# Two transformer layers with self and cross attention on one core: value steps joined behind the next scores, reciprocals spread by DMA, cross setup behind the first projections

## The diff under test

`TOGETHER["av"]` goes from 2 to 4 and `av` has one time per pair, directly behind that of the next pair's last two score steps. The reciprocals (128 x 8) are transposed once to 8 x 128; ScalarE copies that to `r_row`; SyncE stores it to DRAM (`rc`) and loads it back with two broadcasts over 64 partitions each (`rd`). `spread`, its tile and `ones` are gone. The low part of the norm (`low`) moves in layer 1 from GpSimd to VectorE. All times in the tables are new; among them those of the cross setup at the start, which stood ahead of the first pair.

```diff
 PAIR_TIMES True (layer 0)
-        "sm": (0.312, 6.512),
+        "sm": (-6.343, 2.542),
-        "recip": (21.036,),
-        "spread": (21.037,),
-        "r": (27.805,),
-        "rc": (27.51,),
+        "recip": (13.376,),
+        "r": (10.991,),
+        "rc": (11.053,),
+        "rd": (12.829,),
-        "av": (23.301, 27.962),
-        "o": (34.093,),
+        "av": (20.678,),
+        "o": (25.642,),
...
 ONCE_TIMES
-    ("ctxn",): (-91.844,),
-    ("ctxt", 0): (-249.064,),
-    ("vt", 0): (-185.705, -77.312),
-    ("kt", 0): (-189.408, -57.371),
-    ("vw", 0): (-71.358, -43.621, -18.747, -1.658),
+    ("ctxn",): (0.091,),
+    ("ctxt", 0): (-6.159,),
+    ("vt", 0): (-4.846, -4.046),
+    ("kt", 0): (3.601, 4.268),
+    ("vw", 0): (4.232, 16.709, 33.514, 50.694),
...
-TOGETHER = {"sm": 2, "av": 2}
+TOGETHER = {"sm": 2, "av": 4}
...
+            def spill_recips(g):
+                sp.wait_ge(S["r_made"], at("r_made", "rc", g))
+                sp.dma_start(r_s[g % 2].rearrange("h (t q) -> (h t) q", q=P), r_row[:, :]).then_inc(r_spilled, 16)
+
+            def spread_recips(g):
+
+                sp.wait_ge(r_spilled, 16 * (g + 1))
+                if g:
+                    sp.wait_ge(S["o_made"], at("o_made", "o", g - 1))
+                for head in range(2):
+                    sp.dma_start(r_sb[half(head), :], r_s[g % 2, head:head + 1, :].broadcast_to([DH, N])
+                                 ).then_inc(r_in, 16)
...
 def recip_rows(g)   (TensorE)
-                pe.wait_ge(S["r_in_made"], at("r_in_made", "spread", g))
+                pe.wait_ge(S["recip_made"], at("recip_made", "recip", g))
                 claim("r", g)
-                for t in range(QT):
-                    ins = pe.transpose(pj("r", g)[:, t * P:(t + 1) * P],
-                                       r_in[:, t, :, :].rearrange("p h d -> p (h d)"), ident[:, :])
-                ins.then_inc(S["pj_full"], 1)
+                pe.transpose(pj("r", g)[0:2 * QT, 0:P], recips[:, :, :].rearrange("p h t -> p (h t)"), ident[:, :]
+                             ).then_inc(S["pj_full"], 1)
...
 def keep_recips(g)   (ScalarE)
                 if g:
-                    act.wait_ge(S["o_made"], at("o_made", "o", g - 1))
-                act.copy(r_sb[:, :], pj("r", g)).then_inc(S["r_made"], 1)
+                    act.wait_ge(r_spilled, 16 * g)
+                act.copy(r_row[:, :], pj("r", g)[0:2 * QT, 0:P]).then_inc(S["r_made"], 1)
...
 def norm_low(u, n)   (new on VectorE for layer 1; layer 0 stays on GpSimd)
+                f, hi, lo = (h_f, h_hi, h_lo) if n == 0 else (h2_f, h2_hi, h2_lo)
+                dve.wait_ge(S["h_hi_made"], at("h_hi_made", "high", u, n))
+                dve.tensor_tensor(lo[:, :], f[:, :], hi[:, :].bitcast(F32), ALU.subtract).then_inc(S["hlo_dve"], 1)
...
 def divide(g)   (VectorE)
                 dve.wait_ge(S["av_done"], at("av_done", "av", g, KT - 1))
-                dve.wait_ge(S["r_made"], at("r_made", "rc", g))
+                dve.wait_ge(r_in, 16 * 2 * (g + 1))
```

More of the change, by code:

```diff
@@ L92 @@
     True: {
[L93 to L100, removed]
-        "sm": (0.312, 6.512),
-        "max": (5.859, 6.455, 12.181, 14.856),
-        "exp": (2.732, 2.755, 2.76, 2.888, 10.554, 10.834, 12.021, 12.69),
-        "recip": (21.036,),
-        "spread": (21.037,),
-        "r": (27.805,),
-        "rc": (27.51,),
-        "t": (18.285, 18.847, 19.601, 20.042, 20.219, 20.337, 22.986, 24.863),
@@ L109 @@
-        "tc": (17.01, 17.445, 17.503, 19.383, 19.523, 19.599, 22.646, 25.908),
-        "av": (23.301, 27.962),
-        "o": (34.093,),
+        "q": (-21.152,),
+        "rot_q": (-14.367,),
+        "hi_q": (-14.522,),
+        "lo_q": (-10.635,),
+        "k": (-18.737,),
+        "rot_k": (-13.668,),
+        "hi_k": (-13.04,),
+        "lo_k": (-10.39,),
+        "sm": (-6.343, 2.542),
+        "max": (0.181, 1.845, 5.159, 5.259),
+        "exp": (-5.187, -4.804, -3.486, -3.055, 2.692, 3.166, 3.191, 3.646),
@@ L112 @@
+        "recip": (13.376,),
+        "r": (10.991,),
+        "rc": (11.053,),
+        "t": (4.504, 4.538, 7.148, 7.795, 9.819, 11.025, 11.804, 12.642),
+        "tc": (4.072, 4.764, 6.147, 8.357, 8.808, 11.066, 11.123, 11.452),
+        "av": (20.678,),
+        "o": (25.642,),
+        "rd": (12.829,),
     },
     False: {
[L114 to L130, removed]
+        "q": (-13.018,),
+        "hi_q": (-13.193,),
@@ new lines @@
+        "lo_q": (-6.569,),
+        "k": (-13.46,),
+        "hi_k": (-13.529,),
+        "lo_k": (-6.836,),
+        "sm": (-6.099, 4.801),
+        "max": (2.477, 2.803, 9.385, 9.444),
+        "exp": (-2.495, -1.119, -0.977, -0.436, 5.189, 5.357, 5.534, 5.566),
+        "recip": (11.214,),
+        "r": (10.935,),
+        "rc": (10.66,),
+        "t": (7.697, 8.97, 10.177, 11.083, 11.29, 12.93, 13.302, 13.549),
+        "tc": (6.589, 9.384, 10.549, 10.702, 10.847, 10.934, 13.284, 13.525),
+        "av": (22.31,),
@@ L131 @@
+        "o": (40.704,),
+        "rd": (13.538,),
     },
@@ L134 @@
     True: {
[L135 to L178, removed]
+        "norm0": (-34.795,),
+        "root0": (-33.121, -28.229, -28.133, -27.288),
+        "normalise0": (-27.208,),
+        "turn0": (-23.95,),
+        "shift0": (-20.576,),
@@ new lines @@
+        "high0": (-24.677,),
+        "low0": (-24.492,),
+        "v": (-10.992, -0.723, 7.771, 17.347, 38.993, 51.114, 58.197, 76.293),
+        "bias0": (52.942,),
+        "out": (141.526, 141.606, 141.614, 143.114),
+        "res0": (146.656,),
+        "norm1": (147.613,),
+        "root1": (148.487, 149.827, 153.286, 155.242),
+        "normalise1": (155.757,),
+        "bias1": (193.855,),
+        "turn1": (153.36,),
+        "shift1": (156.353,),
+        "high1": (155.415,),
+        "low1": (156.492,),
@@ new lines @@
+        "load": (130.011,),
+        "cq": (161.672, 162.006, 168.73, 172.721, 178.671, 188.194, 196.552, 196.785),
+        "rot_cq": (167.315, 169.369, 174.486, 175.811, 186.835, 192.797, 203.626, 203.734),
+        "cs": (168.274, 176.838, 194.243, 208.369),
+        "turn_c": (173.847, 185.421, 199.836, 213.488),
+        "cmax": (180.802, 186.109, 205.643, 219.724),
+        "csub": (179.375, 183.265, 207.503, 217.804),
+        "cexp": (179.176, 179.599, 210.34, 213.293),
+        "csum": (188.75, 201.067, 220.386, 221.967),
@@ new lines @@
+        "cnorm": (188.104, 196.698, 220.502, 222.09),
+        "turn_p": (190.18, 212.003, 223.88, 225.591),
+        "cout": (222.36, 222.509, 223.319, 224.46),
+        "res1": (228.614,),
+        "norm2": (228.969,),
+        "root2": (229.331, 233.48, 233.55, 236.243),
+        "normalise2": (237.037,),
+        "bias2": (248.145,),
+        "turn2": (233.652,),
+        "shift2": (239.08,),
+        "high2": (233.65,),
+        "low2": (230.238,),
+        "gate": (238.297, 239.364, 239.761, 251.825),
@@ L179 @@
+        "gelu": (238.925, 239.664, 240.263, 252.632),
+        "fout": (251.951, 252.41, 254.352, 258.551),
+        "res2": (261.92,),
     },
     False: {
[L181 to L223, removed]
+        "norm0": (-34.13,),
+        "root0": (-32.131, -28.546, -28.179, -27.485),
@@ new lines @@
+        "normalise0": (-26.226,),
+        "turn0": (-24.108,),
+        "shift0": (-20.812,),
+        "high0": (-24.957,),
+        "low0": (-14.383,),
+        "v": (-13.004, 0.054, 13.121, 17.696, 32.059, 42.431, 83.512, 85.185),
+        "bias0": (93.962,),
+        "out": (149.972, 151.661, 151.977, 153.21),
+        "res0": (161.484,),
+        "norm1": (161.519,),
+        "root1": (163.569, 165.049, 165.05, 166.24),
+        "normalise1": (168.995,),
+        "bias1": (195.18,),
+        "turn1": (166.704,),
@@ new lines @@
+        "shift1": (173.35,),
+        "high1": (167.818,),
+        "low1": (174.792,),
+        "cs": (174.397, 175.401, 188.705, 189.509),
+        "turn_c": (175.69, 180.614, 191.751, 196.893),
+        "cmax": (177.275, 181.454, 195.479, 202.224),
+        "csub": (140.427, 165.05, 220.355, 223.982),
+        "cexp": (175.344, 179.76, 193.174, 195.395),
+        "csum": (183.27, 183.272, 203.315, 204.071),
+        "cnorm": (167.022, 186.272, 228.97, 230.772),
+        "turn_p": (187.496, 195.178, 206.913, 209.489),
@@ new lines @@
+        "cout": (201.234, 204.736, 206.356, 206.357),
+        "res1": (210.203,),
+        "norm2": (219.882,),
+        "root2": (220.671, 221.032, 222.332, 222.579),
+        "normalise2": (223.578,),
+        "bias2": (260.703,),
+        "turn2": (220.843,),
+        "shift2": (223.898,),
+        "high2": (222.019,),
+        "low2": (230.869,),
+        "gate": (226.865, 229.727, 230.669, 234.178),
+        "gelu": (227.319, 227.902, 228.254, 232.568),
+        "up": (228.96, 234.035, 234.324, 235.642),
@@ L224 @@
+        "hid": (237.336, 240.722, 241.493, 242.469),
+        "fout": (235.816, 239.173, 240.628, 241.498),
+        "res2": (247.174,),
     },
@@ L226 @@
 ONCE_TIMES = {
```

(121 more changed lines are left out.)

## The program it belongs to

```python
def _attn(xq, ctx, wq, wkv, wo, bo):          # layer 0; layer 1 the same without _rope
    q = _heads(xq @ wq)
    k, v = jnp.split(ctx @ wkv, 2, axis=-1)
    q = _rope(q, sq, cq); k = _rope(_heads(k), sk, ck)
    sim = jnp.einsum('bhnd,bhmd->bhnm', q, k) * DH ** (-0.5)
    a = jax.nn.softmax(sim, axis=-1)
    o = jnp.einsum('bhnm,bhmd->bhnd', a, _heads(v))
    o = o.transpose(0, 2, 1, 3).reshape(xq.shape[0], xq.shape[1], MID)
    return o @ wo + bo

x = _attn(attn_in, attn_in, ...) + x          # self
x = _attn(cross_in, ctx_n, ...) + x           # cross, 32 context rows
x = gelu(ffn_in @ ff_w1 + ff_b1) @ ff_w2 + ff_b2 + x
```

## The kernel as it stood

| quantity | value |
|---|---|
| median of 3 runs | 1220.19 us (1219.75 to 1222.17) |
| profiled execution | 1224.35 us, span 1222.5 us |
| TensorE busy | 1146.7 us, 94% of the span |
| ScalarE, VectorE, GpSimd busy | 844.1, 806.7, 524.0 us |
| share of the chain that ended last | TensorE 72%, VectorE 9%, GpSimd 9%, ScalarE 5% |
| DMA from issue to landing | 2.4 us for a 256 KB store to DRAM (`vw_s`), 2.2 us for a 64 KB load from it (`vw`) |

### Profiler output for the unedited kernel

One profiled execution on the slowest core, in us unless ns is written; L12 is line 12 of the kernel. 1 busy time (PEld: TensorE's weight loads), 2 busy tenths in 40 slices (PEclk: granted clock), 3 DMA queues, 4 the chain that ended last, 5 costly groups with the idle time before them and its releaser, 6 DMA issues.

```text
span 1222.5 us, 20282 instructions
## 1 busy us (share of the span) xinstructions
PE 1146.7 (94%) x7102; PEld 761.7 (62%) x7102; DVE 806.7 (66%) x1595; ACT 844.1 (69%) x1949; POOL 524.0 (43%) x444
## 2 busy tenths in 40 slices
PE   4799999999999999999999999999999999999955
PEld 3566666566665566555676675776676666766644
DVE  4555767788578874888657875577547764685343
ACT  2487785667766686676866778679768777679601
POOL 1755565985669756796405611131002300131021
PEclk9699999999999999999999999999999999999977
DMA  6212101000000000000010230000000000000000
GB/s 190 78 40 80 42 1 53 1 1 9 2 9 1 1 10 1 10 1 18 10 45 9 36 72 25 1 1 9 10 1 1 10 3 8 1 1 1 9 1 9
DMA packets 37316, 24.80 MB, mean 20 GB/s; under 512 B 18656, under 2 KB 31328, under 8 KB 37216
## 3 DMA queue, kind: packets, MB, share of 16 engines
q1 hardware_dynamic: 36640, 22.45, 6.7%
q10 hardware_dynamic: 576, 1.05, 0.3%
HBM read 17.20 MB, written 6.29 MB: 19 GB/s over the span
## 4 chain that ended last, share of the span: by engine, by line
PE 72%; DVE 9%; POOL 9%; ACT 5%; issue 3%; DMA 1%; SPq 0%; DVEq 0%; POOLq 0%; ACTq 0%
PE o_bank L1014 15%; PE pj_bank L989 15%; PE s_pair L978 13%; PE pj_bank L857 6%; PE pj_bank L1026 5%; PE pj_bank L859 4%; PE pj_bank L858 4%; POOL rot_b L767 3%; DVE h_f L1407 3%; PE pj_bank L1076 2%; PE pj_bank L1060 2%; PE pj_bank L998 2%; ACT arena L1217 2%; POOL rot_a L769 2%; POOL cqT L769 1%
## 5 line engine op out<-in xcount | busy, mean ns | idle before, releaser
L1227 ACT COPY arena<-pj_bank 128x512 f32<-128x512 f32 x512 | 277.3, 607 | 176.0 <-PE pj_bank L989 175.8
L1217 ACT ACTIVATE arena<-s_pair,negmax 128x512 f32<-128x512 f32 x512 | 349.4, 713 | 4.3 <-DVE negmax L1452 3.4
L1452 DVE TENSOR_REDUCE negmax<-s_pair 128x2 f32<-128x1024 f32 x256 | 303.7, 1211 | 50.5 <-PE s_pair L978 49.6
L989 PE MATMUL pj_bank<-ident,arena 128*128 128x128 f32 x2048 | 274.0, 278 | 2.7 <-DVE x_new L1521 2.4
L989 PEld LDWEIGHTS pj_bank<-ident,arena 128*128 128x128 f32 x2048 | 225.2, 141 | 66.1 <-issue 33.3
L1014 PE MATMUL o_bank<-arena,v_sb 128*64 128x512 f32 x1024 | 249.5, 605 | 2.0 <-ACT arena L1227 2.0
L767 POOL TENSOR_TENSOR rot_b<-rot_b,rope_cs 128x512 f32<-128x512 f32 x96 | 125.0, 1302 | 139.6 <-DVE rot_b L1440 139.6
L789 POOL TENSOR_TENSOR r_in<-recips,ones 128x512 f32<-128x512 f32 x64 | 67.0, 1047 | 271.4 <-DVE recips L1460 271.4
L1014 PEld LDWEIGHTS o_bank<-arena,v_sb 128*64 128x64 f32 x1024 | 61.2, 135 | 103.6 <-issue 76.1
L978 PE MATMUL s_pair<-k_hi,q_hi 64*128 64x512 f32 x512 | 118.0, 451 | 6.3 <-POOL k_lo L798 5.3
L1217 ACT ACTIVATION_READ_ACCUMULATOR arena<-s_pair,negmax 128x1 f32 x512 | 117.6, 230 | 0.0
(11 more groups left out here) (172 smaller groups left out, 1832.0 us busy)
## 6 DMA issues: line engine op xcount, KB each, us to landing
stage<-w SPq DMA_DIRECT2D x11, 256.0 KB, 3.0
vw_s<-x_new SPq DMA_DIRECT2D x8, 256.0 KB, 2.4
vw<-vw_s SPq DMA_DIRECT2D x32, 64.0 KB, 2.2
arena<-w ACTq DMA_DIRECT2D x4, 256.0 KB, 4.7
x_sb<-x SPq DMA_DIRECT2D x4, 256.0 KB, 2.9
cqT<-w SPq DMA_DIRECT2D x2, 512.0 KB, 8.6
wo<-w SPq DMA_DIRECT2D x2, 512.0 KB, 7.7
kw_s<-h_hi SPq DMA_DIRECT2D x4, 256.0 KB, 2.6
```

Of the source, the lines that this page charges most:

```text
L989: ins = pe.transpose(pj("t", g, i)[:, t * P:(t + 1) * P], probs[:, g % 2, t, head, kt * P:(kt + 1) * P], ident[:, :])
L1217: act.activation(probs[:, g % 2, t, head, :], scores("sm", g, t)[:, head, :], ACT.Exp, bias=negmax[:, g % 2, t, head:head + 1], accum_out= ...
L1227: act.copy(probsT[:, i // 2, i % 2, :], pj("t", g, i)).then_inc(S["pt_made"], 1)
L1452: dve.tensor_reduce(negmax[:, g % 2, t, :], scores("sm", g, t)[:, :, :], AX_X, ALU.max, negate=True).then_inc(S["max_made"], 1)
```

## Forecast, written ahead of the run

The prediction took TensorE to bound the kernel where the change acts. From 1220.2 us it took 36 us (about 85% of 42 us of removed work) and 10 us at the start: 1174 us, range 1145 to 1200.

## On the chip

Change in run time: -2.5%.

The changed kernel takes 1190.56 us (1187.30 to 1193.64) against 1220.32 us for the kernel before: a ratio of 0.9753, 95% interval 0.9725 to 0.9781, or 29.8 us less. The profiled execution took 1190.98 us, its span is 1189.2 us against 1222.5.

The account below looks back on a forecast made before the run.

Parts of the forecast that it names:

- TensorE's work is paid nearly one for one: Middle of both layers: TensorE is busy 190.68 and 199.35 of 200 us, so work removed shortens the run almost equally.
- Three of four transposes are worth 29.0 us: Transposes of each pair's reciprocals on TensorE: all 256 take 38.7 us, 64 left keep some 9.7, 29.0 go.
- Joining the value steps saves 13 us of layout changes: Value matmuls behind the score block: seven layout changes per pair become five, 0.1 us each, over 64 pairs.
- Together the two take 42 us of work away: TensorE's work: fewer reciprocal transposes (29.0 us) plus fewer layout changes (13 us), of which about 85%, 36 us, is kept.
- The setup's move is worth 10 us: First 40 us: cross setup moves behind the first projections into idle time, counted as 10 of 20.6 us idle.
- The round trip through DRAM is hidden: Reciprocals' store and load, about 5 us, fit before the value block some 7 us behind; otherwise 1238 us; slower: 0.09.
- Waits take 15% of the work saved, 6 us, and the start gives 10 us of idle time back: First-layer waits leave about 85%, 36 of 42 us saved; at the start 10 of 20.6 us idle are filled.

## Looking back

### Why the prediction was right, and which of its steps missed

The kernel became 2.5% faster, 1220.32 to 1190.56 us. The main cause is that TensorE, which is busy for over 90% of the time, has less to do and begins its pairs earlier. Putting three transposes per pair back, as pure work with the order unchanged, cost 20.5 us. Putting the cross setup and the modulation vectors back ahead of the first projections cost 20.6 us. Each figure is good to some 4 us. Taken as additive, which wasn't tried, the two make 41 us, so the rest of the change would have cost some 11 us on balance. That rest is the joined value blocks with the new order made for them, and the low part on VectorE in layer 1; what each of these gave or took is not shown.

- **TensorE's work is paid nearly one for one: right in the main.** In the profiled executions the three transposes put back raised TensorE's busy time by 27.7 us, from 1102.3 to 1130.0, and the span by 24.6; over all runs the time rose by 20.5 us.
- **Three of four transposes are worth 29.0 us: right in kind, too large.** It was three quarters of the group's busy time. 256 transposes had 38.7 us, 64 have 17.5, not a quarter: the busy time of a lone instruction (273 ns) includes its overlap with its neighbours (the next one starts 0.11 us after it, at 48.35 behind 48.24 us), while four in a row share that. The difference of the two rows, 21.2 us, is within the uncertainty what putting three back cost, 20.5.
- **Joining the value steps saves 13 us of layout changes: right as work, wrong as time.** The value matmuls fell from 249.5 to 235.1 us, by 14.4. The prediction counted seven changes per pair before and five after; the traces have 492 and 444 changes of the array's rows or columns in use, 7.7 and 6.9 per pair, and 64 of the 444 go into the reciprocals' 128 x 8. At 0.1 us each that is 5 to 11 us, so a part of the 14.4 is not explained by them. The first score matmul behind another layout holds the engine for 0.33 us and the next for 0.24 in the kernel after too (rows below). The Trainium skill's page "TensorEngine Tiling (Array Packing)", section "Key Properties", says that a change of tiling mode drains the engine. The later start of about 0.1 us fits that, but the traces don't single a drain out: the first projection behind transposes of the same 128 x 128 layout also holds the engine for 0.31 us and the next for 0.23 (starts at 49.72, 50.03 and 50.26 us). And the prediction treated the place of the block as free. In the old order, joining the steps alone made the kernel 80 us slower, since 111 score blocks then waited 58.8 us for exponentials. In the new order, parting them again in 48 of 64 pairs, with the second half behind the next pair's first transposes, cost 55 us.
- **Together the two take 42 us of work away: near, by luck.** TensorE's busy time fell by 44.4 us, but the two terms named measured 21.2 and 14.4. The rest, 8.8 us on balance, was not in the prediction: transposes of the probabilities, 2048 as before, show 11.5 us less (262.5 against 274.0), and setup matmuls run partly faster (eight of them took 2.07 us at 36.77 us before, where the granted clock was 0.54, and eight of the same kind 1.16 us at 40.80 us after).
- **The setup's move is worth 10 us: too small by half.** It counted the idle time of the first 40 us, of which nothing was filled (18.48 us busy, 19.37 before). What counted was when the first pair begins: its first scores moved from 47.15 us in the kernel before to 28.67. With the setup put back they came at 49.65 us, and the time was 20.6 us longer: TensorE had 11.7 us more idle time and 9.4 us more busy time, as its matmuls of 512 columns followed each other by 0.43 us until 53 us, where in the kernel after they do so until 35 us and by 0.23 behind that.
- **The round trip through DRAM is hidden: right, with little to spare in places.** In all 64 pairs the loads landed before the division began, by 0.9 us at the least. From the issue of the store to the last landing it took 5.2 us in the median, as the 5 us of the prediction, and 12.2 us at the longest. The last rows of this section show that the division never waited for it.
- **Waits take 15% of the work saved, 6 us, and the start gives 10 us of idle time back: this is the step that failed.** It made TensorE's idle time fall by 4 us; it rose by 11.1, from 75.8 to 86.9. In the first 80 us it fell by 4.0 (25.9 to 21.9), not 10, and behind them it rose by 15.1 (49.9 to 65.0), not 6. With that the forecast of 1174 us was 16.6 us too low, inside its range of 1145 to 1200. New waits are at the norms (25.6 us for the normalised rows, before 21.1), at the projections behind them, and at score blocks that wait for exponentials (8.1 us, before 1.0). Four stretches at half clock behind such waits, which the kernel before doesn't have, add some 6.5 us of busy time by an estimate (last section). Moving the transposes of the second norm, with the two steps behind them, later in the order lowered that wait to 14.2 us and left the time the same (a ratio of 0.9740 to the kernel before, against 0.9753), so this place in the order doesn't hold the loss. Which order would avoid it stays open.

Why the new place of the value block works, in the kernel after, TensorE and then ScalarE (start, duration, instructions):

```profile
53.26 0.50 PE L988 MATMUL s_pair<-k_hi,q_hi 64*128 64x512 f32 x2
53.59 0.39 PE L988 MATMUL s_pair<-k_hi,q_lo 64*128 64x512 f32 x2
53.83 0.39 PE L988 MATMUL s_pair<-k_lo,q_hi 64*128 64x512 f32 x2
...
54.84 3.65 PE L1022 MATMUL o_bank<-arena,v_sb 128*64 128x512 f32 x16
58.42 2.48 PE L999 MATMUL pj_bank<-ident,arena 128*128 128x128 f32 x20
```

```profile
55.52 0.69 ACT L1225 ACTIVATE arena<-s_pair,negmax 128x512 f32<-128x512 f32 x1
...
57.43 0.21 ACT L1225 ACTIVATION_READ_ACCUMULATOR arena<-s_pair,negmax 128x1 f32 x1
57.52 0.69 ACT L1225 ACTIVATE arena<-s_pair,negmax 128x512 f32<-128x512 f32 x1
58.09 0.21 ACT L1225 ACTIVATION_READ_ACCUMULATOR arena<-s_pair,negmax 128x1 f32 x1
```

The last two score steps end at 54.8 us. Their exponentials run from 55.52 to 58.3 us, and the transposes that need them start at 58.42. The joined value block, 54.84 to 58.49 us, covers that latency almost exactly. Half a block can't: with the blocks parted again, the transposes behind the first half waited for the exponentials 34 times, 33.7 us in all.

What the loads of the reciprocals made others wait for, in the kernel after (the tile that they write: durations, who waited on what, landing times):

```profile
L723 SPq DMA_DIRECT2D r_sb<-r_s x128: 444/552/601, 50.0 to 1125.3; - x128
L1484 DVE TENSOR_TENSOR oT<-o_bank,r_sb x64: 647/686/693, 58.5 to 1129.1; 128x512 f32<-128x512 f32 x64
...
  PE o_bank L1022: 48.3, 29
...
DMA to landing us min/median/max: 2.7/2.8/4.0
```

Where the division stood still, it waited for the value block (48.3 us in 29 cases), never for the load, which lands 2.8 us after its issue in the median and 4.0 at the latest.

### What to carry to other kernels

When one engine bounds a kernel, price removed work by the difference of rows, or by putting it back as idle work of the same shape: a share of a group's busy time overstates it. A block of work has two values, the time it takes and the latency it covers; before joining or moving it, look up what waited behind it, since here the saved layout changes (11 to 14 us of the value matmuls' busy time) were small beside the waits for exponentials that opened where the block no longer covered them (34 to 59 us, in kernels that took 55 to 80 us longer). And at the start, ask when the first unit of the main loop begins, not how much idle time there is.

### What the runs showed of the hardware that wasn't expected

Short stretches at half clock appear in the steady state of the kernel after, where the kernel before had a granted clock of 1.00 in every stretch read from 80 to 1150 us. Busy time by stretch (length, busy time of TensorE, its weight loads, VectorE, ScalarE and GpSimd, granted clock, DMA):

```profile
182.60:186.00 3.40, 0.02 (x2) 0.01 (x1) 3.40 (x6) 1.66 (x5) 2.53 (x2) 1.00 0.10 37
186.00:189.70 3.70, 3.70 (x16) 2.39 (x16) 2.99 (x5) 1.14 (x2) 2.36 (x2) 0.54 0.00 0
...
476.20:479.60 3.40, 3.40 (x14) 1.12 (x12) 2.61 (x3) 3.02 (x7) 3.32 (x3) 0.52 0.00 0
561.50:564.90 3.40, 3.33 (x8) 2.28 (x9) 3.20 (x8) 2.37 (x4) 1.97 (x3) 0.52 0.00 0
704.90:708.30 3.40, 3.34 (x8) 2.27 (x10) 0.06 (x1) 2.06 (x4) 0.00 (x0) 0.52 0.83 154
```

TensorE stood idle for 3.4 us, waiting for a norm, and in the 3.7 us behind that the granted clock was 0.54, near the lower of its two levels (1.2 of 2.4 GHz); matmuls that follow each other by 0.23 us elsewhere did so by 0.43. Before the second of these stretches TensorE had stood idle for 3.38 us, until 474.66 us; the third and fourth began with the end of waits of 1.95 and 2.05 us. Nearly half of the 13.9 us of the four, some 6.5 us, is lost by an estimate from these rows. A new wait can so cost more than its own length. An equally long wait at another place (3.38 us, 327.84 to 331.22 us) had no such stretch behind it: from 331.20 to 334.90 us the granted clock was 1.00.
